# The stages behind the main loop, rebuilt: expert weights through rings, the last norm by batch, the second layer staggered over batches

### What is the reference?

```python
# layer 0
xn = layernorm(x)
u  = xn + msa(layernorm(xn) * ln1_w + ln1_b)                # attention B, 16 heads of 8
z  = layernorm(u) * ln2_w + ln2_b
e  = argmax(z @ gate_w + gate_b)                            # one of 8 experts for each token
x  = x + attention_A(dynamic_conv(xn)) + u + gelu(z @ w1[e]) @ w2[e]     # w1: 128x512, w2: 512x128
# layer 1
xn = layernorm(x)
s  = causal((xn @ WQ) @ (xn @ WK).T / sqrt(128))            # 512 x 512 a batch
a  = softmax(s) @ (xn @ WV)
y  = square(relu(xn @ W_fc.T)) @ W_proj.T
mem = 0                                                     # five steps, y is added in each
mem = 0.9 * mem + y - (mem > 1);  spikes += (mem > 1)
out = x + a + spikes / 5
```

### What was edited?

Experts: GpSimd now copies both w1 and w2 of a tile into rings of four buffers, and the loops of TensorE, ScalarE and VectorE are unrolled over the 23 tiles that can be in use; only GpSimd loads expert numbers into registers. The addition of acc2 to acc1 goes from GpSimd (one operation) to VectorE (one for each batch). The stores are four DMAs, of 8, 8, 4 and 4 tiles. The gathers stay as they are.

Norm: sum, statistics, variance, logarithm and normalisation are done for each batch, as its gathers land.

Layer 1: WQ and WK are multiplied with each other once, near the start of the kernel, so that a batch has one product (queries) where it had two, and the scores take the normalised rows themselves. TensorE, ScalarE and VectorE follow written-out orders in which the next batch's transposes, queries, values and hidden products stand between the stages of the present one. The spike test moves from VectorE to GpSimd: VectorE computes the four membranes, two operations each, and GpSimd tests and adds them, two operations each.

```diff
...
+USED_TILES = SLOT_TILES - 1
+W_BUFS = 4
+EXPERT_STORES = ((0, 8), (8, 16), (16, 20), (20, SLOT_TILES))
...
-        w1s = oA
+        w1s = eAf[:, 2048:4096].rearrange("p (u f) -> p u f", u=W_BUFS)
+        w2s = eAf[:, 4096:6144].rearrange("p (u f) -> p u f", u=W_BUFS)
...
-        qkC = eBf[:, 0:1024].rearrange("p (u t) -> p u t", u=2)
-        pC = eBf[:, 1024:3072].rearrange("p (q t) -> p q t", q=QT)
-        pT = hT[:, 0:1280].rearrange("p (n t) -> p n t", n=10)
+        gC = eBf[:, 0:512]
+        pC = eBf[:, 512:2560].rearrange("p (q t) -> p q t", q=QT)
+        pT = eBf[:, 2560:3840].rearrange("p (n t) -> p n t", n=10)
+        cT = eAf[:, 7040:7296].rearrange("p (n d) -> p n d", n=2)
...
-        Q_ORDER = (2, 3, 0, 1)
+        Q_ORDER = (1, 3, 2, 0)
+        COLUMNS = (0, 96)
...
-            with sp.Fori(0, SLOT_TILES // 4) as i:
-                sp.wait_ge(s_yo, i * 4 + 6)
-                sp.dma_start(expert_out.rearrange("(i u p) d -> i p u d", p=P, u=4)[i], yo[:, bass.ds(i * 4, 4), :]).then_inc(s_st, 16)
-            with sp.Fori(0, BATCH) as b:
-                sp.wait_ge(s_fin, b + 2)
-                sp.dma_start(out_v[b], acc1[:, bass.ds(b * QT, QT), :]).then_inc(s_out, 16)
+            rows_out = expert_out.rearrange("(s p) d -> p s d", p=P)
+            for lo, hi in EXPERT_STORES:
+                sp.wait_ge(s_yo, min(hi, USED_TILES))
+                sp.dma_start(rows_out[:, lo:hi, :], yo[:, lo:hi, :]).then_inc(s_st, 16)
+            for b in range(BATCH):
+                sp.wait_ge(s_fin, b + 1)
+                sp.dma_start(out_v[b], acc1[:, b * QT:(b + 1) * QT, :]).then_inc(s_out, 16)
...
-            g.tensor_tensor(acc1[:], acc1[:], acc2[:], ALU.add).then_inc(s_sum, 1)
-            pool.wait_ge(s_sc, 16 * NT)
             pool.wait_ge(s_we, 16 * 4)
             pool.wait_ge(s_es, 1)
+            for _ in range(W_BUFS):
+                g.sem_inc(s_hf, 1)
+                g.sem_inc(s_yf, 1)
             with g.Fori(0, SLOT_TILES // 4) as i:
                 _, which = nc.values_load_multi_w_load_instructions(expert_of[0:1, bass.ds(i * 4, 4)], engines=(mybir.EngineType.Pool,),
                                                                     min_val=0, max_val=EXPERTS - 1)
                 for u in range(4):
                     pool.wait_ge(s_hf, i * 4 + (u + 1))
-                    g.tensor_copy(w1s[:, u % 2, :], w1e[:, bass.ds(which[u], 1), :].rearrange("p e f -> p (e f)")).then_inc(s_w1s, 1)
-            pool.wait_ge(s_st, 16 * (SLOT_TILES // 4))
+                    g.tensor_copy(w1s[:, u, :], w1e[:, bass.ds(which[u], 1), :].rearrange("p e f -> p (e f)")).then_inc(s_w1s, 1)
+                    pool.wait_ge(s_yf, i * 4 + (u + 1))
+                    g.tensor_copy(w2s[:, u, :], w2e[:, bass.ds(which[u], 1), :, :].rearrange("p e n d -> p (e n d)")).then_inc(s_w2s, 1)
+            pool.wait_ge(s_st, 16 * len(EXPERT_STORES))
             for n in range(NT):
                 g.indirect_dma_start(yg[:, n, :], None, expert_out,
                                      bass.IndirectOffsetOnAxis(slot[:, n:n + 1], 0)).then_inc(s_ga[n // QT], 16)
             for b in range(BATCH):
-                pool.wait_ge(s_ga[b], 16 * QT)
-
-            g.sem_inc(s_fin, 1)
-            with g.Fori(0, BATCH) as b:
-                pool.wait_ge(s_fin, b + 1)
-                for n in range(1, 5):
-                    pool.wait_ge(s_sp, b * 14 + (3 * n + 16))
-                    if n > 1:
-                        pool.wait_ge(s_cnt, b * 5 + (n + 4))
-                    g.tensor_tensor(cnt, spk[0] if n == 1 else cnt, spk[n], ALU.add).then_inc(s_cnt, 1)
-                pool.wait_ge(s_cnt, b * 5 + 9)
-                g.tensor_tensor(cnt, cnt, col(23).broadcast_to([P, SEQ]), ALU.mult).then_inc(s_cnt, 1)
-                pool.wait_ge(s_cnt, b * 5 + 10)
-                pool.wait_ge(s_loa, b * 4 + 8)
-                a = acc1[:, bass.ds(b * QT, QT), :]
+                y = y_spk[b % 2]
+                pool.wait_ge(s_yc, b + 1)
+                if b > 0:
+                    pool.wait_ge(s_fin, b)
+                g.tensor_scalar(cnt, y, 1.0, 0.2, ALU.is_gt, ALU.mult).then_inc(s_cnt, 1)
+                for n in range(4):
+                    pool.wait_ge(s_sp, 8 * b + 2 * n + 2)
+                    if n > 0:
+                        pool.wait_ge(s_cnt, 5 * b + n + 1)
+                    g.tensor_scalar(fire, mem[n], -1.0, 0.2, ALU.is_lt, ALU.mult).then_inc(s_fire, 1)
+                    pool.wait_ge(s_fire, 4 * b + n + 1)
+                    pool.wait_ge(s_cnt, 5 * b + n + 1)
+                    g.tensor_tensor(cnt, cnt, fire, ALU.add).then_inc(s_cnt, 1)
...
+            for n in range(USED_TILES):
+                act.wait_ge(s_hf, W_BUFS + n + 1)
+                if n >= 2:
+                    act.wait_ge(s_yf, W_BUFS + n - 1)
+                s.activation(heT[n % 2][:], ps[:, 2 + n % 2, :], ACT.Gelu_apprx_tanh).then_inc(s_hr, 1)
...
+            def query_copy(b):
+                act.wait_ge(s_lq, b + 1)
+                s.copy(gC, ps[:, 0, :]).then_inc(s_lqc, 1)
...
+            def ffn_copy(b):
+                act.wait_ge(s_fy, b + 1)
+                if b >= 2:
+                    act.wait_ge(s_cnt, 5 * (b - 1))
+                    act.wait_ge(s_sp, 8 * (b - 1))
+                s.copy(y_spk[b % 2], ps[:, ffn_bank(b), :]).then_inc(s_yc, 1)
...
+            pe.wait_ge(s_col, 16 * N_COLS)
+            for n in range(2):
+                m = t.transpose(ps[:, 7, n * P:(n + 1) * P], c_w[:, n, :], ident)
+            m.then_inc(s_wct, 1)
+            pe.wait_ge(s_wcc, 1)
...
-            def hidden(i, u):
-                pe.wait_ge(s_w1s, i * 4 + (u + 1))
-                pe.wait_ge(s_hr, i * 4 + (u + 1))
+            def hidden(n):
+                pe.wait_ge(s_w1s, n + 1)
+                if n >= 2:
+                    pe.wait_ge(s_hr, n - 1)
                 for f in range(FB):
-                    mm = t.matmul(ps[:, 2 + u % 2, f * P:(f + 1) * P],
-                                  w1s[:, u % 2, f * P:(f + 1) * P],
-                                  zsT[:, bass.ds(i * 4 + u, 1), :].rearrange("p s t -> p (s t)"), start=True, stop=True)
+                    mm = t.matmul(ps[:, 2 + n % 2, f * P:(f + 1) * P], w1s[:, n % W_BUFS, f * P:(f + 1) * P], zsT[:, n, :],
+                                  start=True, stop=True)
                 mm.then_inc(s_hf, 1)
-            def expert_output(i, u, which):
-                pe.wait_ge(s_yo, i * 4 + (u + 1))
-                pe.wait_ge(s_hr, i * 4 + (u + 3))
+            def expert_output(n):
+                pe.wait_ge(s_w2s, n + 1)
+                if n >= 2:
+                    pe.wait_ge(s_yo, n - 1)
+                pe.wait_ge(s_hr, n + 1)
                 for f in range(FB):
-                    mm = t.matmul(ps[:, 6 + u % 2, 0:P], heT[u % 2][:, f * P:(f + 1) * P],
-                                  w2e[:, bass.ds(which, 1), f, :].rearrange("p e d -> p (e d)"), start=(f == 0), stop=(f == FB - 1))
+                    mm = t.matmul(ps[:, 6 + n % 2, 0:P], heT[n % 2][:, f * P:(f + 1) * P], w2s[:, n % W_BUFS, f * P:(f + 1) * P],
+                                  start=(f == 0), stop=(f == FB - 1))
                 mm.then_inc(s_yf, 1)
-            pe.wait_ge(s_we, 16 * 4)
-            pe.wait_ge(s_es, 1)
...
+            hidden(0)
+            for n in range(1, USED_TILES):
+                hidden(n)
+                expert_output(n - 1)
+            expert_output(USED_TILES - 1)
+            pe.wait_ge(s_yo, USED_TILES)
...
+            def queries(b):
+                pe.wait_ge(s_ytc, b + 1)
+                t.matmul(ps[:, 0, :], c_w[:, 0, :], ynT[:, b * SEQ:(b + 1) * SEQ], start=True, stop=True).then_inc(s_lq, 1)
...
+            norm_transposes(0)
+            queries(0)
+            ffn_hidden(0, 0)
+            values(0)
+            ffn_hidden(0, 1)
+            for b in range(BATCH - 2):
+                scores(b)
+                norm_transposes(b + 1)
+                ffn_out(b)
+                queries(b + 1)
+                values(b + 1)
+                weight_transposes(b)
+                ffn_hidden(b + 1, 0)
+                attention_out(b)
+                ffn_hidden(b + 1, 1)
+            last = BATCH - 1
+            scores(last - 1)
+            norm_transposes(last)
+            ffn_out(last - 1)
+            queries(last)
+            ffn_hidden(last, 0)
+            weight_transposes(last - 1)
+            ffn_hidden(last, 1)
+            values(last)
+            scores(last)
+            ffn_out(last)
+            attention_out(last - 1)
+            weight_transposes(last)
+            attention_out(last)
...
+            def batch_moments(b):
+                mean, dif, var = (small[:, k + QT * b:k + QT * b + QT] for k in (MEAN, DIF, VAR))
+                of = stat[:, QT * b:QT * b + QT, :]
+                a = acc1[:, b * QT:(b + 1) * QT, :]
+                dve.wait_ge(s_sum, b + 1)
```

(305 more changed lines are left out.)

26 lines of the change are left out of this document (2 added, 24 removed).

### What does the profiler show before the change?

The page is one execution under the profiler, slowest core; times in us unless marked ns, Lnnn a source line. Parts: engine busy times, 40 slices in busy tenths (PEclk is TensorE's granted clock), DMA queues, the critical chain, the costliest instruction groups (busy, mean ns, idle before and its releaser), DMA issues.

```text
span 1043.4 us, 14589 instructions
## 1 busy us (share of the span) xinstructions
PE 856.9 (82%) x5734; PEld 430.0 (41%) x5735; DVE 676.8 (65%) x877; ACT 472.2 (45%) x623; POOL 188.7 (18%) x270
## 2 busy tenths in 40 slices
PE   2787988979999989999899999989869778807882
PEld 2443343424342433424344342434425357805552
DVE  5748859577868687786868778686485311123685
ACT  3355454654554646455464644637332232205451
POOL 6020121110202011020201102000000632260344
PEclk9799999989999999999999999999977888957997
DMA  7150000000000000000000000000050121010000
GB/s 210 66 207 1 18 19 19 18 5 15 16 4 18 2 19 3 17 16 3 19 1 18 11 9 19 2 3 1 3 161 1 41 61 30 20 50 1 10 10 20
DMA packets 29278, 30.39 MB, mean 29 GB/s; under 512 B 6403, under 2 KB 19206, under 8 KB 29222
## 3 DMA queue, kind: packets, MB, share of 16 engines
q1 hardware_dynamic: 19510, 18.62, 5.8%
q0 software_dynamic: 7696, 10.04, 3.7%
q10 hardware_dynamic: 2016, 0.93, 0.4%
HBM read 16.99 MB, written 11.53 MB: 27 GB/s over the span
## 4 chain that ended last, share of the span: by engine, by line
PE 60%; DVE 18%; ACT 9%; DMA 4%; issue 4%; SPq 3%; POOL 2%; ACTq 0%; DVEq 0%; POOLq 0%; PEldq 0%
PE ps L976 6%; PE ps L963 6%; PE ps L943 5%; PE ps L922 4%; DVE maxA L1251 3%; PE ps L987 3%; PE ps L1028 3%; ACT eB L733 3%; DVE eA L1256 3%; PE ps L926 3%; PE ps L924 3%; PE ps L928 3%; PE ps L1063 3%; PE ps L998 3%; PE ps L1010 3%
## 5 line engine op out<-in xcount | busy, mean ns | idle before, releaser
L1247 DVE TENSOR_REDUCE maxB<-ps 128x2 bf16<-128x1024 f32 x128 | 153.3, 1227 | 72.9 <-PE ps L935 72.9
L1251 DVE TENSOR_REDUCE maxA<-ps 128x16 bf16<-128x1024 f32 x128 | 155.7, 1220 | 34.5 <-PE ps L1010 34.4
L1256 DVE TENSOR_TENSOR eA<-eA,ps 128x1024 f32<-128x1024 f32 x128 | 149.7, 1215 | 17.3 <-PE ps L987 17.3
L729 ACT ACTIVATE eA<-ps 128x1024 f32<-128x1024 f32 x128 | 128.1, 1026 | 65.2 <-PE ps L928 56.1
L733 ACT ACTIVATE eB<-ps 128x1024 f32<-128x1024 f32 x128 | 125.2, 1023 | 42.4 <-PE ps L995 40.9
L976 PE MATMUL ps<-eA,v_all 128*32 128x512 f32 x1024 | 123.7, 612 | 1.4 <-DVE eA L1256 1.4
L605 POOL TENSOR_TENSOR cr<-cr,cw 128x512 f32<-128x512 f32 x16 | 20.3, 1270 | 401.9 <-DVE cw L1260 401.9
L751 ACT COPY oA<-ps 128x512 f32<-128x512 f32 x32 | 18.5, 578 | 123.8 <-PE ps L976 123.8
L987 PE MATMUL ps<-cfl,spread 64*128 64x512 f32 x256 | 58.2, 492 | 17.3 <-DVE eA L1256 5.2
L1010 PE MATMUL ps<-KH,QH 64*128 64x512 f32 x256 | 59.0, 474 | 14.2 <-DVE maxA L1251 9.3
L578 POOL DMA_DIRECT2D QB<-q_rows x64 | 33.0, 516 | 201.2 <-ACT eB L733 169.4
(11 more groups left out here) (212 smaller groups left out, 1268.8 us busy)
## 6 DMA issues: line engine op xcount, KB each, us to landing
q_rows<-big SPq DMA_DIRECT2D x12, 256.0 KB, 2.6
k_rows<-big SPq DMA_DIRECT2D x12, 256.0 KB, 2.4
QB<-q_rows POOLq DMA_DIRECT2D x64, 48.0 KB, 2.0
KB<-k_rows POOLq DMA_DIRECT2D x64, 48.0 KB, 2.0
big<-in_L_ffn_w_dram SPq DMA_DIRECT2D x2, 1024.0 KB, 8.0
by_expert<-cw POOLq DMA_DIRECT2D x1, 1536.0 KB, 8.4
eB<-by_expert SPq DMA_DIRECT2D x3, 512.0 KB, 5.5
expert_out<-v_all SPq DMA_DIRECT2D x6, 256.0 KB, 2.3
```

The lines of the kernel that those rows point to most:

```text
L729: s.activation(eA[:, 2 * pair:2 * pair + 2, 2 * h + j % 2, :], t, ACT.Exp, scale=SCALE_A).then_inc(s_eA, 1)
L1247: v.tensor_reduce(top[:, h, :, 0:1], t, AX_X, ALU.max).then_inc(s_maxB, 1)
L1251: v.tensor_reduce(top[:, :, NCH * h:NCH * h + NCH], t.rearrange("p i (c k) -> p i c k", c=NCH), AX_X, ALU.max).then_inc(s_maxA, 1)
L1256: v.tensor_tensor(e, e, t, ALU.mult).then_inc(s_wts, 1)
```

### What were the times without the change?

| What | us |
|---|---|
| median of three runs | 1042.61 |
| profiled execution: its own time / its span | 1045.16 / 1043.4 |
| end of the transposed, scaled expert tiles on ScalarE | 848.0 |
| expert loop on TensorE | 851.0 to 912.8 |
| last expert output moved out; last store | 913.3; 915.8 |
| 16 gathers issued on GpSimd; last one landed | 916.0 to 935.4; 937.8 |
| TensorE works on layer 1 | 942.2 to 1027.1 |
| end of the span | 1043.4 |
| layer 1, one iteration of the batch loop | 18.6 |
| granted TensorE clock, mean of 915 to 940, then 940 to 965, 965 to 1015 | 0.56, 0.76, 1.00 |

### What was expected?

Everything behind the main loop, from 848 us, was taken as a serial tail. Savings of 18 and 2 (experts), 12 (gathers), 13 (layer 1) and 7 us (tail) make 52, less 1 for the weight product: 990 us, range 972 to 1006.

### What happened to the run time?

New time over old: 0.9625, so faster.

The changed kernel took 1003.32 us, the median of four runs (997.71 to 1009.40), where the kernel before took 1044.06 us beside it; the ratio is 0.9625, with a 95% interval from 0.955 to 0.970. The profiled execution has a span of 1000.9 us.

| Stretch | before, us | after, us |
|---|---|---|
| start to the scaled copy of the expert tiles (main loop) | 843.9 | 846.4 |
| from there to the last expert output moved out | 69.4 | 46.1 |
| from there to TensorE's first product of layer 1 | 28.9 | 13.2 |
| from there to the end | 101.2 | 95.2 |

What follows compares the result with a forecast made beforehand.

Steps and rivals of the forecast that it cites:

- the first two parts: Forecast savings before layer 1 starts: 20 us in the expert loop and 12 us in gathers and normalisation.
- Experts: Expert loop: without TensorE's register loads 1.9 us a tile, 44 us; 18 us saved, 2 more from moving acc2's addition.
- Gathers and norm: Ahead of layer 1: gathers stay serial, only the first four needed; 13.5 us in place of 26, 12 us saved.
- Layer 1: Staggered batches: TensorE sets the pace, VectorE and GpSimd need 12 to 15 us a batch; 13 us saved, tail 7.
- the tail behind TensorE's last product: End of kernel: shrinks from 16 us to about 9, since the last spikes start earlier; 7 us saved.
- TensorE's side of that step: TensorE in layer 1: about 16.5 us a batch, four staggered batches 72 us where they took 85; 13 us saved.

### Why the prediction held, and which step of it failed

The forecast was 990 us with a range from 972 to 1006; measured were 1003.3 us. Direction and range held. The gains were forecast as 20 us in the experts, 12 us ahead of layer 1 and 20 us in layer 1; the traces show 23.3, 15.7 and 6.0 us. The main cause of the measured gain is thus ahead of layer 1: an expert loop in which TensorE no longer stops, and a layer 1 that starts on the first gathered batch. Most of what the rebuilt layer 1 should have given went into GpSimd's spike tests. That the range held is in part luck: the 7.0 us that the first two parts gave beyond their forecast made up for half of the 14 us that layer 1 lacked.

- **Experts: the time right, the cause named only in part.** The step was that TensorE loses 1.60 us in four tiles to register loads, that 1.78 us a tile is left, and that GpSimd's two copies might make it 1.9. The changed kernel ran 0.89 us groups back to back, and the loop took 41.6 us (850.5 to 892.2) where 44 were forecast: the copies, 0.61 us each, stayed out of the way. With the register loads put back on TensorE, and w2 read in place, the kernel took 1017.9 us, and the experts 57.9 us in place of 46.1. But the loop before took 61.8 us, and 24 tiles of 1.78 us with the pauses of 1.6 us (8.1 us in all) make only some 51 of them. The step did not say where the rest was. Its largest part was TensorE's clock: four of the six iterations before began with a granted clock of 0.50 to 0.59 (near the lower level of 1.2 GHz) after TensorE had stood still, which cost 6.5 us; in the changed loop, without the pauses, it was 1.00 throughout. The rest, an estimated 4.4 us, are slower groups at the turn from one iteration to the next (7.87 us for four tiles at full clock, in place of 7.14).
- **Gathers and norm: right, sized a little low.** The 16 gathers stayed serial, but layer 1 began 10.7 us after the first of them was issued (895.0 to 905.7), where 13.5 were forecast; sum, statistics and normalisation of one batch took 4.3 us and not 6. When the norm was made to wait for all gathers, this stretch, from the last expert output to the start of layer 1, grew by 15.1 us, and the kernel took 1022.4 us.
- **Layer 1: here the prediction failed.** The step was that VectorE and GpSimd need an estimated 12 to 15 us a batch, less than TensorE's 16.5. GpSimd needs 17.0 us of work, and 17.9 with its hand-overs. No measurement of a spike test on GpSimd stood behind the estimate: for ten operations it comes to 1.2 to 1.5 us each, and a test measures 1.98 us. GpSimd is busy 23.6 of 25 us between 940 and 965, and its chain runs unbroken from 925.4 us to the last store. So layer 1 fell from 101.2 to 95.2 us, not to 81. TensorE's part of it took 74.4 us where 72 were forecast; the tail behind TensorE's last product, forecast to shrink from 16 to 9 us, grew to 20.8 us, as GpSimd was still counting.
- **TensorE's side of that step was right, and sized a little high.** With GpSimd's four later tests and additions left out, layer 1 took 76.9 us, TensorE was busy 24.98 of 25 us between 940 and 965, and the kernel took 985.7 us. The staggered order lets TensorE finish in 67.4 us, where 72 were forecast; GpSimd's later tests and additions cost 18.3 us. The tail of 9.5 us of that kernel says nothing on the forecast 9, as it lacks most of the count.
- **A slow-down between VectorE and GpSimd is the second limit, and not the first.** In the changed kernel a test takes 1.92 us even when VectorE has stopped, as this timeline of GpSimd and VectorE, 984 to 997 us, shows:

```profile
985.54 2.17 POOL L668 TENSOR_SCALAR big<-v_all 128x512 f32<-128x512 f32 x1 [0.16 <-POOL big L671]
985.97 0.98 DVE L1531 SCALAR_TENSOR_TENSOR v_all<-v_all 128x512 f32<-128x512 f32 x1
...
987.07 1.13 DVE L1541 SCALAR_TENSOR_TENSOR acc<-ps,small,acc 128x128 f32<-128x128 f32 x4
...
989.22 1.92 POOL L668 TENSOR_SCALAR big<-v_all 128x512 f32<-128x512 f32 x1 [0.16 <-POOL big L671]
...
992.64 1.92 POOL L668 TENSOR_SCALAR big<-v_all 128x512 f32<-128x512 f32 x1 [0.16 <-POOL big L671]
```

Beside VectorE it is 2.17 us. So VectorE costs a test 0.25 us, and 1.92 us are GpSimd's own. With VectorE idle throughout, a batch would be an estimated 5 x 1.92 + 5 x 1.27 = 16.0 us of work on GpSimd in place of 17.0. But with the tests moved back to VectorE the kernel took 995.5 us, not the 985.7 us of the kernel without the later ones: GpSimd then waited for VectorE. VectorE had five tests of 0.43 us more in a batch, and three of its membrane updates took 1.64 us, as they started while a GpSimd addition was running, and not 0.68 us. How much of the time either costs is not shown.

What stays open: which of the edits that stay when the register loads are put back (the ring, the unrolled loop, the tile left out, the addition moved off GpSimd) brought which part of the 11.5 us that the experts then still gain, why the clock fell at some pauses and not at others, and whether the weight product near the start costs anything.

### What carries over to other kernels?

Before work moves to an engine with idle time, cost it there, by that very operation: GpSimd was busy 18% of the span before, and one comparison of 128x512 took it 1.5 to 2 us where VectorE needs 0.43. In a staggered pipeline add up each engine's work for one round; the period is no shorter than the largest sum (17.0 us of work on GpSimd, 17.9 us with the hand-overs here), whatever the order gains on another engine. A pause can cost more than its own length: here TensorE's clock had fallen after some of them, and the groups behind such a pause took at least 1.4 us longer. Waiting for the first piece and not for all is worth the whole difference when the end of the kernel hangs on that start: 15 us here, none of it made up later.

### What was not expected of the hardware?

GpSimd's time for one 128x512 float32 operation with a single full SBUF tensor depends much on what is done: 0.61 us for a copy, 1.04 us for a product with a broadcast column, 1.49 us for a comparison, 1.92 us for a comparison and a multiplication (the last two beside an idle VectorE). The page GPSIMD Engine Reference of the Trainium skill, in its section Engine selection, has one-input operations roughly at line rate; the comparison differs, at 1.49 us against VectorE's 0.43, and the measurement decides.

VectorE's update with two inputs in SBUF takes 0.68 us alone, and 1.64 us when a GpSimd addition has started before it. The page SBUF — State Buffer of the Trainium skill, in its section Who interferes with whom, says that such a VectorE instruction contends with a GpSimd instruction that reads SBUF, and that the order of issue decides which of them waits. Beside GpSimd's additions the traces agree. Beside its tests, which read SBUF too, they do not in full: in the changed kernel an update at 945.11 us took 0.69 us inside a test that ran from 943.68 to 945.85 us, and there the measurement decides.
